# A fused four-layer block on eight cores: new instruction order, a rebuilt end, and epsilon as a third group of statistics

**Profiler page.** The page is one execution under the profiler, slowest core; times in us unless marked ns, Lnnn a source line. Parts: engine busy times, 40 slices in busy tenths (PEclk is TensorE's granted clock), DMA queues, the critical chain, the costliest instruction groups (busy, mean ns, idle before and its releaser), DMA issues. The chain is left out here.

```text
span 185.8 us, 4319 instructions; the slowest of 8 cores (183.3 to 185.8 us)
## 1 busy us (share of the span) xinstructions
PE 170.5 (92%) x1532; PEld 148.7 (80%) x1532; DVE 148.5 (80%) x426; ACT 86.1 (46%) x214; POOL 63.0 (34%) x94
## 2 busy tenths in 40 slices
PE   7987976679899999999999999999999999987993
PEld 7986975667887988988888888878898967966782
DVE  0479899798998998998999889889898678543552
ACT  2069992638586528555153152342443453220540
POOL 5001285388786132331355112341441133101100
PEclk9999997999999999999999999999999999999699
DMA  6799995000000000000000000000000000000000
GB/s 163 192 288 290 299 323 167 4 0 4 0 0 5 0 2 4 0 0 4 0 5 2 4 0 0 4 0 2 4 0 0 0 0 4 2 4 0 0 0 28
DMA packets 4116, 8.36 MB, mean 45 GB/s; under 512 B 512, under 2 KB 1920, under 8 KB 3840
## 3 DMA queue, kind: packets, MB, share of 16 engines
q1 hardware_dynamic: 4096, 8.10, 14.9%
HBM read 7.96 MB, written 0.13 MB: 44 GB/s over the span
## 5 line engine op out<-in xcount | busy, mean ns | idle before, releaser
L1683 DVE SCALAR_TENSOR_TENSOR wout_f<-hb,gates,wout_f 128x256 f32<-128x256 f32 x62 | 30.4, 491 | 6.4 <-ACT wout_f L687 2.0
L679 ACT ACTIVATE hb<-EX 128x512 f32<-128x512 f32 x35 | 20.7, 593 | 24.4 <-PE EX L1148 24.3
L1148 PE MATMUL EX<-we_hi,x_hi 128*128 128x512 f32 x70 | 23.9, 423 | 0.1
L1148 PE MATMUL EX<-we_lo,x_hi 128*128 128x512 f32 x70 | 22.7, 406 | 0.0
L1148 PE MATMUL EX<-we_hi,x_lo 128*128 128x512 f32 x70 | 22.7, 406 | 0.0
L1148 PEld LDWEIGHTS EX<-we_hi,x_lo 128*128 128x128 f32 x70 | 13.7, 195 | 3.3
L1148 PEld LDWEIGHTS EX<-we_lo,x_hi 128*128 128x128 f32 x70 | 13.4, 192 | 3.1
L402 POOL TENSOR_TENSOR r2m<-u,mhalf 128x1 f32<-128x1 f32 x8 | 6.1, 766 | 23.5 <-DVE u L1571 23.5
L406 POOL TENSOR_TENSOR rs_f<-var_f,mhalf 128x1 f32<-128x1 f32 x9 | 5.3, 585 | 24.2 <-DVE var_f L1617 24.2
L1148 PEld LDWEIGHTS EX<-we_hi,x_hi 128*128 128x128 f32 x70 | 11.7, 195 | 1.5 <-ACT hb L679 0.5
L427 POOL TENSOR_TENSOR we_f<-we_f 128x256 f32<-128x256 f32 x9 | 6.7, 748 | 16.8 <-DVE we_f L1740 12.3
(11 more groups left out here) (271 smaller groups left out, 488.9 us busy)
## 6 DMA issues: line engine op xcount, KB each, us to landing
we_f<-in_wexp SPq DMA_DIRECT2D x2, 1024.0 KB, 13.8
wqkv_f<-in_wqkv SPq DMA_DIRECT2D x2, 384.0 KB, 4.7
rw<-in_rows SPq DMA_DIRECT2D x1, 644.0 KB, 16.2
xs<-in_x SPq DMA_DIRECT2D x1, 640.0 KB, 9.3
sbd<-in_wlast SPq DMA_DIRECT2D x2, 256.0 KB, 7.1
kT<-in_wlast SPq DMA_DIRECT2D x2, 256.0 KB, 8.4
c<-in_cst SPq DMA_DIRECT2D x1, 266.5 KB, 6.5
xs<-in_x SPq DMA_DIRECT2D x1, 256.0 KB, 6.9
```

The source lines that it names most:

```text
L679: act.activation(hb[:, g, :], EX[:, g % 2, :], ACT.Gelu_apprx_tanh).then_inc(f_gelu, 1)
L1148: last = pe.matmul(EX[:, g % 2, :], h[:, P * k:P * k + P], w[:, k, group(g)], start=(k == 0 and i == 0), stop=(k == KH - 1 and i == 2))
L1683: dve.scalar_tensor_tensor(out=acc[:, e % 2, :], in0=h, scalar=gates[:, e:e + 1], in1=acc[:, (e + 1) % 2, :], op0=ALU.mult, op1=ALU.add).t ...
```

**Timings so far.**

- median of 3 runs: 188.17 us (187.93 to 188.26)
- the profiled execution: time: 187.96 us
- its span, slowest core (core 0): 185.8 us
- spans of the other cores: 183.3 to 184.2 us
- granted TensorE clock, mean of a core: 0.982 (core 0), 0.987 to 0.997 (others)
- busy, core 0: PE, DVE, ACT, POOL: 170.5, 148.5, 86.1, 63.0 us

**Task.**

```python
x = x + attn_a(layernorm(x))   # ternary weights, decayed causal linear attention, chunks of 128
x = x + ffn(layernorm(x))      # 8 experts, top 2, gelu, then out_w
x = x + attn_b(layernorm(x))   # q = (q@fq1+b)*(q@fq2+b), k alike; causal linear attention; norm per head
x = x + ffn(layernorm(x))      # the same weights as above
# layernorm: (x - mean) / sqrt(var + 1e-5);  x is 1 x 1024 x 256, 16 heads of 16
```

**Modification.** Five things change. (1) The layer norms of the residual stream: the tile of statistics gets a third group of three numbers (0, 0, 256 x epsilon), set once, so that the aggregated variance holds epsilon already and the addition of its own is left out. (2) GpSimd's causal product over 8 heads is issued as two over 4. (3) The own tile's second attention: its state and output lie in two banks, one per half, and the last product of keys is made on VectorE. (4) The own tile's residual enters its bank as a product with the identity; its norm, transposes and evacuations run by halves; the last two experts' shares are summed by products with diagonal matrices of the gates. (5) All four engines' lists are in a new order; TensorE's products over the tiles ahead remain the same ones.

```diff
+            for st in (st_f, st_b):
+                pool.memset(st[:, 6:8], 0.0)
+                pool.memset(st[:, 8:9], D * LN_EPS).then_inc(s_ones, 1)
...
-                pool.tensor_tensor(rs_f[:], var_f[:], mhalf[:, 0:1], ALU.pow).then_inc(f_rs, 1)
+                pool.tensor_tensor(rs_f[:], mv_f[:, 1:2], mhalf[:, 0:1], ALU.pow).then_inc(f_rs, 1)
...
-                pool.tensor_tensor(decay[:, 8:16, :], decay[:, 8:16, :], causal.unsqueeze(1).to_broadcast([P, 8, P]),
-                                   ALU.mult).then_inc(s_decay1, 1)
+                for m in (8, 12):
+                    last = pool.tensor_tensor(decay[:, m:m + 4, :], decay[:, m:m + 4, :],
+                                              causal.unsqueeze(1).to_broadcast([P, 4, P]), ALU.mult)
+                last.then_inc(s_decay1, 1)
...
-            exp_table()
             scaled_weights(1)
+            exp_table()
             scaled_weights(2)
             hi_h(0)
             ternary(1)
             ternary(2)
             token_decays()
-            hi_h(1)
             evac_qkv(0)
+            hi_h(1)
...
+            gelu_table()
             evac_qT(3)
...
-            gelu_table()
-            gelu(0, 0)
...
             project(0)
             turn_h(1)
+            warm_up(4)
+            turn_h(2)
             turn_qk(0)
+            state_products(0)
+            sum_magnitudes(1)
             project(1)
-            sum_magnitudes(1)
-            turn_h(2)
             fold(0)
             project(2)
-            state_products(0)
...
+            def own_residual():
+                pe.wait_ge(b_o, KH)
+                pe.matmul(TA[:, D:2 * D], ident, x2_own, start=True, stop=False)
...
+            def first_own():
+                for k in range(KH):
+                    xk = x_hi[:, P * k:P * k + P]
+                    pe.wait_ge(f_hi, LAST + 1 + k)
+                    pe.matmul(router_bank(LAST)[:, 0:2 * E], xk, wr[:, k, :], start=(k == 0), stop=(k == KH - 1),
+                              skip_group_check=True)
+                    for w in (we_hi, we_lo):
+                        pe.matmul(EX[:, 0, :], xk, w[:, k, group(0)], start=(k == 0 and w is we_hi), stop=False)
...
+            def shares_own(e):
+                pe.wait_ge(b_dg, e - E + 3)
+                pe.wait_ge(f_gelu, GROUPS * LAST + e - 2)
+                for k in range(KH):
+                    pe.matmul((TF, GB)[k][:, 0:P], hb[:, GROUPS - 1, D * (e % 2) + P * k:D * (e % 2) + P * k + P],
+                              shares[:, e - E + 2], start=(e == E - 2), stop=False)
+
+            def sum_own():
+                pe.wait_ge(f_acc, (E - 1) * LAST + 6)
+                for k in range(KH):
+                    pe.matmul((TF, GB)[k][:, 0:P], acc[:, 0, P * k:P * k + P], ident, start=False,
+                              stop=True).then_inc(f_aT, 1)
...
             project_k(7)
-            keep_clock(1)
             values_b(7)
             state_values()
             state_b(7)
             heads_own()
             inter_b()
+            keep_clock(1)
             sums_own()
-            keep_clock(5)
+            keep_clock(3)
+            keep_clock(1)
             turn_r()
-            keep_clock(1)
+            own_residual()
             project_out(8)
             keep_clock(8)
+            keep_clock(1)
             turn_x(8)
-            keep_clock(1)
-            router(8)
-            experts(8, 0)
+            first_own()
             experts(8, 1)
             experts(8, 2)
             experts(8, 3)
+            shares_own(6)
+            shares_own(7)
+            sum_own()
             keep_clock(5)
-            turn_a(8)
             mix_out(8)
             keep_clock(1)
...
-                    dve.tensor_tensor(xc, TA[:, D:2 * D], x2_own, ALU.add).then_inc(a_x, 1)
...
+                    dve.wait_ge(a_y, LAST + 1)
+                    dve.bn_stats(st_f[:, 0:6], TA[:, D:2 * D]).then_inc(f_st, 1)
...
-            def var_x(u):
-                since(dve, f_mv, u + 1)
-                dve.tensor_scalar(var_f[:], mv_f[:, 1:2], LN_EPS, None, ALU.add).then_inc(f_var, 1)
...
-            def spread_b(u):
-                since(dve, k_mv, u + 1)
-                dve.tensor_scalar(var_b[:], mv_b[:, 1:2], LN_EPS, None, ALU.add).then_inc(k_var, 1)
...
+            def diagonals():
+                dve.wait_ge(f_gate, LAST + 1)
+                for i in range(2):
+                    dve.tensor_scalar(shares[:, i], ident, gates[:, E - 2 + i:E - 1 + i], None,
+                                      ALU.mult).then_inc(b_dg, 1)
...
+            def last_keys():
+                dve.wait_ge(k_G, NT - 2)
+                dve.wait_ge(k_f1, NT + 1)
+                dve.wait_ge(k_f, NT + 1)
+                dve.tensor_tensor(kk, f1, f2, ALU.mult).then_inc(k_last, 1)
```

More of the change, by code:

```diff
@@ L252, in build @@
         b_o = sem("b_o")
+        b_dg = sem("b_dg")
+        k_last = sem("k_last")
+        b_xr = sem("b_xr")
         ld_id = sem("ld_id")
@@ L779, in _ @@
             hi_z(0)
+            expert_hi(1, 0)
+            expert_hi(1, 1)
             evac_qkv(4)
+            expert_hi(1, 2)
             evac_kT(4)
-            expert_hi(1, 1)
-            expert_hi(1, 2)
+            hi_h(5)
             evac_qT(4)
-            hi_h(5)
-            values_hi()
+            expert_hi(0, 1)
             squares_o(1)
             hi_z(1)
+            mixture_hi()
             evac_qkv(5)
             hi_x(0)
-            mixture_hi()
+            expert_hi(1, 3)
+            gelu(0, 0)
+            evac_kT(5)
             expert_hi(0, 2)
             expert_hi(0, 3)
-            gelu_table()
-            gelu(0, 0)
-            expert_hi(1, 3)
+            evac_qT(5)
             hi_h(6)
             gelu(0, 1)
+            tanh(0)
+            hi_z(2)
+            squares_o(2)
+            first_share(0)
             gelu(0, 2)
-            tanh(0)
-            evac_kT(5)
             gelu(0, 3)
[L803 to L806, removed]
             hi_x(1)
@@ L854, in _ @@
             gelu(4, 3)
+            hi_b(2)
+            squares_o(6)
+            hi_z(6)
             hi_x(5)
-            hi_z(6)
-            squares_o(6)
+            hi_a(4)
+            tanh(5)
             gelu(5, 0)
-            tanh(5)
-            hi_a(4)
+            first_share(5)
             gelu(5, 1)
+            hi_b(3)
             gelu(5, 2)
-            first_share(5)
+            squares_o(7)
+            hi_z(7)
+            hi_x(6)
+            tanh(6)
             gelu(5, 3)
[L865 to L870, removed]
             gelu(6, 0)
             hi_b(4)
+            hi_a(5)
             gelu(6, 1)
@@ L875, in _ @@
             gelu(6, 2)
+            gelu(6, 3)
             hi_x(7)
-            gelu(6, 3)
+            gelu(7, 0)
             hi_b(5)
             tanh(7)
-            gelu(7, 0)
+            hi_a(6)
+            first_share(7)
             gelu(7, 1)
-            first_share(7)
-            hi_a(6)
+            gelu(7, 2)
             copy_values(5)
-            gelu(7, 2)
             gelu(7, 3)
@@ L1049, in heads_own @@
                         for j in range(4):
-                            last = pe.matmul(TA[ROWS * j:ROWS * j + ROWS, P * f:P * f + P],
+                            last = pe.matmul(own_out(f)[ROWS * j:ROWS * j + ROWS, :],
                                              padded(0)[:, 4 * f + j, e, :], pr[:, 4 * j + 2 * f + e, :],
-                                             start=(f == 0 and e == 0), stop=False, skip_group_check=True)
+                                             start=(e == 0), stop=False, skip_group_check=True)
                 last.then_inc(a_o, 1)
@@ L1090, in project_out @@
                         last = pe.matmul(TA[:, D:2 * D], z[:, P * k:P * k + P], w[:, k, :],
-                                         start=(k == 0 and i == 0), stop=(k == KH - 1 and i == len(passes) - 1))
+                                         start=(k == 0 and i == 0 and u < LAST),
+                                         stop=(k == KH - 1 and i == len(passes) - 1))
                 last.then_inc(a_y, 1)
@@ L1101, in turn_x @@
                 for k in range(KH):
-                    last = pe.transpose(TF[:, D + P * k:D + P * k + P], xn[:, P * k:P * k + P], ident)
-                last.then_inc(f_T, 1)
+                    if u == LAST:
+                        pe.wait_ge(f_xn, u + 1 + k)
+                        pe.transpose((TF, KB)[k][:, D:D + P], xn[:, P * k:P * k + P], ident).then_inc(f_T, 1)
+                    else:
+                        last = pe.transpose(TF[:, D + P * k:D + P * k + P], xn[:, P * k:P * k + P], ident)
+                if u < LAST:
+                    last.then_inc(f_T, 1)
             def router(u):
                 since(pe, f_hi, u + 1)
-                if u < LAST:
-                    since(pe, f_lo, u + 1)
+                since(pe, f_lo, u + 1)
                 if u == 0:
@@ L1122, in router_lo @@
```

(159 more changed lines are left out.)

547 lines of the change are left out of this document (268 added, 279 removed).

**After the run.** The kernel now needs 3.8% less time.

The kernel after takes 181.53 us (median of 4 executions, 179.67 to 185.22) against 188.2 us before: ratio 0.9616, 95% interval 0.9543 to 0.9688, worked out without the execution of 185.22 us, in which three cores took over 180 us. The forecast, 186.6 us and at best 184.9, was far too slow.

What follows compares the result with a forecast made beforehand. TensorE's dense stretch was taken to set the time, by its start and the chain behind it: 188.17 - 1.35 (tail) + 0.5 (table load) - 0.7 (gaps) = 186.6 us, range 184.9 to 188.2.

Steps and rivals of the forecast that it cites:

- The gaps: TensorE's gaps between 10 and 60 us: the new order may close some of them, 0.7 us gained.
- The table load: ScalarE's start: Exp table load behind first scaling delays h's evacuation and first projection about 1 us, half absorbed: 0.5 lost.
- The tail: The chain behind TensorE's dense stretch, at the kernel's end: it gets shorter, 1.35 us gained in sum.
- the residual as a matrix product: At the end: the own tile's residual addition (0.42 us) becomes a matrix product in slack, 0.45 us gained.
- the dropped addition of epsilon: At the end: the addition of epsilon (0.15 us) and a hand-over go, 0.2 us gained.
- Norm, transposes and evacuations by halves: At the end: norm, transpose and evacuation run in halves, 0.2 us gained.
- The shares summed by diagonals: At the end: two shares scaled by diagonals on TensorE replace weighted additions partly behind the last gelu, 0.5 us saved.
- The dense stretch: TensorE from 60 to about 150 us, almost without gap: its work stays, and relieving VectorE does not set its end.
- A low-clock stretch: Core 0, clock 0.79 from 170 to 178 us: its place moves the slowest core 1 to 2 us either way; none added.

**Why the prediction was wrong.**

The direction was right, the size wrong: 1.6 us were forecast, 6.67 us measured (188.2 to 181.53 us).

The main cause was not in the sum at all: VectorE operations that stood beside a long GpSimd instruction and were held until it ended. In the old order VectorE's centring of tile 5, a product of two operands in SBUF, started 0.1 us after GpSimd's causal product of 2.35 us. It took 2.53 us instead of 0.48, on every core. TensorE stood still for 2.54 us behind it, and on five of eight cores a low granted clock followed (0.66 to 0.77 from 30 to 35 us).

Moving that one call in the old kernel gains 2.3 us (188.0 to 185.65), issuing the product there in two halves 2.0 us (to 186.02). Put back into the new kernel, with the product whole, such a collision costs 3.7 us (185.2 against 181.5 us). That is more than the first two because two operations are held there on three of the cores. So this one collision is worth three tenths to just over half of the 6.67 us, the largest part that any run shows.

That a VectorE operation is held so is also what the Trainium skill states, "SBUF — State Buffer", section "SBUF: two separate sides": the pair of ports that VectorE and GpSimd share is "an exclusive lock, not a bandwidth split", taken by an operation with two SBUF inputs, among others, for the whole instruction. The traces agree: the centring took 2.53 us beside a product of 2.35, and 1.44 us beside one cut in two (2.68 us together), while the subtraction with an operand in PSUM took its usual 0.41 us beside a running product. The page names operations in a two-port mode too, and could so account for scalings of SBUF data, which were held as well (2.57 us instead of 0.41 beside the whole product); no run here shows the mode.

Step by step:

- The gaps. The prediction put 0.7 us on TensorE's gaps between 10 and 60 us that the new order may close. This is the step that failed. Up to the first mask, which starts at 33.5 us in the old kernel and at 28.95 in the new, 4.55 us were gained (median of the cores), and 0.9 us more up to the own tile's mask. The number was a guess. The row of 2.53 us for an operation whose like take 0.48, and the wait of 2.54 us behind it, stood in the trace of before.
- The table load. ScalarE's Exp table load, moved behind the first scaling, was to delay the evacuation of h and the first projection by 1 us, half of it absorbed. No delay shows: the evacuation came at 11.29 us on core 0, where it was at 12.14 before, and the first projection at 12.3 us instead of 12.7 (medians). I read this move alone, and not with another one of the same change, the sum of the weights' magnitudes ahead of twelve warm-up products, which brought their mean 2.0 us earlier (8.23 against 10.27 us on core 0). With that sum put back behind them in the new kernel, the first projection starts at 14.4 us, and the kernel takes 182.63 us instead of 181.53. So a later start was a real danger, and the early sum paid for it. In the old lists the early sum gives nothing (ratio 1.001).
- The tail was to give 1.35 us. From the own tile's mask to the end the gain was 1.25 us, but the sum came out near by luck, since only part of its terms hold. On core 6 the residual as a matrix product and the dropped addition of epsilon gave 0.7 us, as forecast (VectorE's residual or statistics to the norm: 2.02 us before, 1.40 after; the start of the sums of heads to there is 0.1 shorter). Norm, transposes and evacuations by halves, put at 0.2 us, gave 0.1 (norm to the last gelu: 7.75 us before, 7.69 after). The shares summed by diagonals, put at 0.5 us saved, lost 0.3: from the last gelu to the last addition 3.44 us before, 3.78 after, since VectorE's own five shares (2.84 us) start after the gates and end last. The own state in two banks gave 0.6 us that was not in the sum (own mask to the sums of heads: 8.30 to 7.71 us), and 0.2 us lie behind the last addition. These are readings of the two traces; none was tried alone.
- The dense stretch sets the time, so VectorE's relief does not count there. This held where it was read: from 60 to 80 us TensorE is busy 20.00 of 20 us in both kernels, and 170.3 against 170.5 us in all.
- A low-clock stretch moves the slowest core by 1 to 2 us. The size held, the place did not: the one of before lay at 170 to 178 us, the one of after at 31 to 40. Three of the four executions of after lie between 179.67 and 181.54 us, though the median of the eight cores stays at 177.35 to 177.6; in the profiled one core 3, with a clock of 0.53 from 35 to 40 us, ends 2.2 us behind that median.

What stays open: three calls moved in the old kernel (this centring, the sum of magnitudes, the third addition to the state) bring the first mask to 30.85 us, and not to the 28.95 of the new one. In that kernel three small VectorE operations still take 2.17 us, held beside GpSimd's instructions, and 0.86 us in the new kernel; so 1.3 of these 1.9 us look like more of the same cause, but no run moved them. The cause of the 0.9 us between the first and the own tile's mask is open.

**What to carry to other kernels.**

Where a kernel's end is fixed by a full engine, look for what delays the start of the full stretch, and look there first for single operations that take several times what others of their form take: each is a wait that no row calls a wait. Put VectorE's operations on two SBUF operands, and its scalings of SBUF data, where GpSimd runs nothing long, or cut GpSimd's instruction in pieces. Read all moves in a stretch of a reordering together: one that costs a microsecond may be paid by another that alone gives nothing.

**What the runs showed of the hardware.**

- A hold by GpSimd is not bound to large operations: with the centring moved in the old kernel, an operation on 4 elements per lane (a multiplication and an addition of constants, SBUF to SBUF) took 0.92 us instead of 0.17, while statistics (0.39 to 0.41 us), their aggregation (0.17), a reciprocal (0.18) and subtractions from PSUM (0.40) ran at their usual length beside the same instructions of GpSimd.
- A tenth of a microsecond decides who is held: in the new kernel with the collision put back, the centring started 0.1 to 0.3 us ahead of GpSimd's product on five cores and took 0.47 us, and 0.02 us ahead of it on three and took 2.65.
- A held VectorE operation is booked as busy. VectorE shows 4.97 of 5 us busy from 25 to 30 us on core 0 of before, 2 us of it held.
- Which cores get the low clock after one and the same gap differs: with TensorE's busy time at 2.45 or 2.46 of 5 us on all eight cores from 25 to 30 us, cores 1, 3 and 6 kept the full clock and the other five fell to 0.66 to 0.77 in the 5 us after.
